# A DLRM tower: which blocks look up nine tables, a Gram cut in three parts between layer 1's chunks, and two tables split through PSUM

## The chip, the cores and the metric

The kernel runs on one core of one Trainium2 chip. The metric is the device time of one execution in microseconds (us), as the median of several executions.

## The reference

For each of 2048 samples, 26 embedding rows of 128 words are taken from 26 tables by the sample's ids. With the sample's dense vector these are 27 items. The features are the dense vector, the 26 products of dense vector and embedding, and the 325 products of each pair of embeddings. Then come three layers:

```
e = stack([tbl_f[ids[:, f]] for f in range(26)], axis=1)
sd = einsum('bfd,bd->bf', e, dense);  ss = einsum('bfd,bgd->bfg', e, e)
h = concat([dense, sd, ss[:, iu, ju], dense], axis=1)
h = maximum(h @ W_top1 + b_top1, 0)      # 607 -> 512
h = maximum(h @ W_top2 + b_top2, 0)      # 512 -> 256
y = h @ W_top3                           # 256 -> 1
```

Ten of the tables have 1000 rows; the others have up to 125000.

## The kernel before

The samples are 16 tiles of 128 (N = 16), two tiles to a block (T = 2), eight blocks (S = 8). Tile t of block s is written (s, i) with i = t mod 2.

**Two ways to an embedding.** The ten small tables (LOOKED) can be looked up on TensorE: VectorE compares the ids with row numbers (`compare_ids`, L594) and makes a one-hot matrix for a pair of tables in one of three buffers; TensorE multiplies the table with it (`look_up`, L353 and L355). To keep float32 accuracy each table is held as a high part and a low part, so one table costs 8 matmuls with `table_hi` and 8 with `table_lo`, 256 columns each. All other tables are gathered by GpSimd: one indirect DMA per table and tile brings 128 rows into `rows[i]` (L328), 16 tables in four quads of four, and TensorE turns each quad by four transposes (`turn(s, i, k)`, L388). A buffer `rows[i]` is used again two tiles later, quad by quad, once its `turn` is done.

**The tenth table.** Its rows can come either way. In block 0 tables 8 and 9 are gathered (`gather_extra`, L307) and turned (`turn_extra`, L362). In the blocks with s < TEN = 5 table 9 is gathered, by two more indirect DMAs, into `last_rows`; in blocks 5 to 7 it is looked up. So block 0 looks up eight tables, blocks 1 to 4 nine, blocks 5 to 7 ten.

**The split of the tables, in block 0 (once).** ScalarE writes the rounded table to `table_hi` (L481), VectorE subtracts it from the raw table to give `table_lo` (`table_low`, L579). For tables 0 to 7 ScalarE first writes one more rounded copy into PSUM (`hi_for_low`, L480), and VectorE subtracts that one; the two copies are in the Gram's banks `gm` and in `mx_banks`, in turn. For tables 8 and 9 VectorE subtracts `table_hi` itself, which is in SBUF. After table 7 VectorE clears `gm` (L639), and between tables 8 and 9 it adds two weight blocks that are in SBUF (L643).

**A tile.** ScalarE copies lookups and turned rows out of PSUM into `eT` (L489, L500). `gram(s, i)` multiplies the 27 items of each of the tile's 128 samples with themselves: 128 small products into `gm`, 27 columns each; a float32 product shows as two matmuls in the trace, so 256 (L400). VectorE transposes them and packs 351 features (`features`, L599 to L616), TensorE turns these (`turn_feats`, L410), and `layer1` makes four chunks of 128 outputs, each two matmuls on the dense vector (L418) and six on the features (L423). Chunks 0 and 1 go to one half of `mx`, 2 and 3 to the other; ScalarE takes them out as h1a and h1b (L513). `layer2` (L433) waits for them, and VectorE ends the tile (`last_layer`, L624, L627).

**Order.** Each engine follows a list written by hand. TensorE runs a hardware loop over the blocks; its order in a block is: lookups of pairs 0 to 3 with `turn_feats` of the block before and `turn(s, 0, 0..2)` between them; `last_pair`; `turn(s, 0, 3)`; `layer1` of the previous block's second tile; `gram(s, 0)`; `turn(s, 1, 0)` and `(s, 1, 1)`; `layer2` of that tile; `turn(s, 1, 2)`; `turn_feats` of the first tile; `turn(s, 1, 3)`; `layer1` of the first tile; `gram(s, 1)`; `layer2`. After the loop come `turn_feats`, `layer1` and `layer2` of tile 15. GpSimd's queue holds the gathers of all tiles in order; the two of `gather_extra` stand ahead of the fourth quad of a block's first tile. SP issues the ids, the dense vectors, the tables and the weights.

Of the kernel before, what the change touches and what calls it, by code (L numbers as in the profile page):

```python
# [44 lines left out]
def dlrm_tower_kernel(nc, dense_columns, ids, id_columns, tables, W_top1, b_top1, W_top2, b_top2, W_top3, y):  # L45
    fp32 = mybir.dt.float32
    fp32r = mybir.dt.float32r
# [26 lines left out]
    NM0 = 8  # L74
    TEN = 5
    PAIRS, PAIRS0 = NM // 2, NM0 // 2
# [3 lines left out]

    RAW_AT = (0, 1, 2, 0, 1, 2, 0, 1, 2, 0)
    RAW_COUNT = [RAW_AT[:j + 1].count(RAW_AT[j]) for j in range(NM)]
    order = slot_order(F)
# [31 lines left out]
    with ctx:  # L115
# [175 lines left out]
        def _(pool):  # L291
# [6 lines left out]
            def gather_extra(s):  # L298

                if s > 0:  # L300

                    pool.wait_ge(looked_up, PAIRS * s)
                    pool.sem_inc(pool_steps, 1)
                for h in range(0 if s == 0 else 1, 2):
                    for i in range(T):
                        f = LOOKED[NM0 + h]
                        pool.indirect_dma_start(  # L307
                            extra[h][:, i, :], None, tables[f],
                            bass.IndirectOffsetOnAxis(ids_sb[:, T * s + i, f:f + 1], 0)
                        ).then_inc(extra_in, 16)  # L310

            for t in range(N):
# [3 lines left out]
                for k in range(FILLS):  # L316
                    if t % T == 0 and k == FILLS - 1 and t < T * TEN:
                        if t == 0:
                            pool.wait_ge(ids_in, 16)
                            pool.sem_inc(pool_steps, 1)  # L320
                        gather_extra(t // T)
# [12 lines left out]
        def _(pe):  # L334
# [30 lines left out]
            def last_pair(s):  # L365

                q = PAIRS - 1
                pe.wait_ge(looked_copied, PAIRS * s + q)
                with pe.If(s > 0):
                    pe.wait_ge(onehot_ok[q % HOT], VC * len(range(q % HOT, PAIRS, HOT)) * s + VC * (q // HOT + 1))  # L370
                    pe.wait_ge(hi_ok, NM)
                    pe.wait_ge(lo_ok, NM)
                    look_up(q, 0)
                with pe.If(s < 1):
                    pe.wait_ge(extra_in, 16 * 2 * T)
                    turn_extra(q, 0)
                with pe.If(s > TEN - 1):
                    look_up(q, 1).then_inc(looked_up, 1)
                with pe.If(s < TEN):
                    pe.wait_ge(extra_in, 16 * T * s + 16 * 2 * T)  # L380
                    turn_extra(q, 1).then_inc(looked_up, 1)

# [7 lines left out]

            def gram(s, i):

                pe.wait_ge(looked_copied, PAIRS * s + PAIRS + 1)
                pe.wait_ge(turned_copied, T * FILLS * s + FILLS * i + FILLS + 1)
                pe.wait_ge(dense_copied, T * s + i + 1)
                pe.wait_ge(gram_turned, T * s + i + 1)
                for at in range(GT):
                    for c in range(GS):
                        items = eT[:, P * i + GT * c + at, 0:ITEMS]
                        last_mm = pe.matmul(gm[SLOT * c:SLOT * c + ITEMS, at, 0:ITEMS], items, items,  # L400
                                            start=True, stop=True)
                last_mm.then_inc(gram_done, 1)

# [8 lines left out]

            def layer1(t, i):

                pe.wait_ge(h2_taken, t + 1)
                for m in range(M1):
                    out = mx[1 - m // 2]
# [19 lines left out]
            def any_block(s):  # L437
# [7 lines left out]
                last_pair(s)  # L445
                turn(s, 0, FILLS - 1)
                with pe.If(s > 0):
                    layer1(T * s - 1, 1)
                gram(s, 0)
                turn(s, 1, 0)  # L450
# [8 lines left out]
                pe.wait_ge(w1_in, 16)  # L459
                layer1(T * s, 0)  # L460
                gram(s, 1)
                pe.wait_ge(w2_in, 16)
# [5 lines left out]
            turn_feats(N - 1, 1)  # L468
            layer1(N - 1, 1)
            layer2(N - 1)  # L470

        @block.scalar
        def _(act):
            def table_high(j):
                act.wait_ge(raw_in[RAW_AT[j]], 16 * RAW_COUNT[j])
                if j < NM0:
                    if j >= 2:

                        act.wait_ge(lo_ok, j - 1)
                    act.activation(hi_for_low[j % 2].bitcast(fp32r), raw_table(j), ACT.Copy).then_inc(hi_for_low_ok, 1)  # L480
                act.activation(table_hi[:, j, :, :].rearrange("p c d -> p (c d)"), raw_table(j),  # L481
# [89 lines left out]
        def _(dve):  # L571
            def table_low(j):
                if j < NM0:
                    dve.wait_ge(hi_for_low_ok, j + 1)
                    high = hi_for_low[j % 2]
                else:
                    dve.wait_ge(hi_ok, j + 1)
                    high = table_hi[:, j, :, :].rearrange("p c d -> p (c d)").bitcast(fp32)
                dve.tensor_tensor(table_lo[:, j, :, :].rearrange("p c d -> p (c d)"), raw_table(j), high,  # L579
                                  ALU.subtract).then_inc(lo_ok, 1)  # L580
# [123 lines left out]
```

## Time and profile before

| | |
|---|---|
| median of 3 runs | 365.65 us (365.32 to 367.21) |
| the profiled execution's own time | 365.62 us |
| its span, first to last instruction | 363.4 us |
| mean granted TensorE clock over the span | 0.991 of full speed |
| gathers on GpSimd | 256 into `rows`, 10 into `last_rows`, 2 into `gram_i` |

The span is what the profile shows; the 2.2 us beside it lie around the first and last instruction. Engines are PE (TensorE's matmuls), PEld (its weight loads), DVE (VectorE), ACT (ScalarE), POOL (GpSimd) and SP.
### The profile page before, as it was taken

What the parts mean: (1) busy time and instruction counts of PE and PEld (TensorE: products, weight loads), DVE (VectorE), ACT (ScalarE), POOL (GpSimd) and SP (SyncE); (2) the same over time, 40 slices, a digit from 0 to 9 for tenths busy, and PEclk for the clock granted to TensorE, in tenths of its full rate; (3) what the DMA queues carried; (4) which work ended last, traced back from release to release, by engine and by line L of the source; (5) the groups of instructions that cost most, each with busy time, mean ns of one, the idle gap of its engine ahead of it and who ended that gap; (6) DMA issues with size and microseconds to landing.
All of it is one profiled execution on the core that took longest, in us unless ns stands there. A gap on an engine that the chain in (4) does not pass through costs nothing.

```text
span 363.4 us, 14159 instructions
## 1 busy us (share of the span) xinstructions
PE 322.5 (89%) x6236; PEld 305.6 (84%) x6236; DVE 261.7 (72%) x500; ACT 111.0 (31%) x219; POOL 255.9 (70%) x275
## 2 busy tenths in 40 slices
PE   0465876999999999999799997999999999999996
PEld 0454866999889978998689987999889998899985
DVE  3999868699749976698837976399467987492221
ACT  3658321123303322132312333122231323023331
POOL 5777777777777777777777777777777777777300
PEclk9999889999999999999999999999999999999999
DMA  5966843334332343133232442224331333311100
GB/s 208 314 224 200 269 117 88 83 92 111 80 87 84 92 107 88 56 104 102 70 93 58 103 116 70 74 80 112 90 87 52 113 95 77 87 57 51 36 0 3
DMA packets 20381, 36.63 MB, mean 101 GB/s; under 512 B 6253, under 2 KB 9197, under 8 KB 20364
## 3 DMA queue, kind: packets, MB, share of 16 engines
q1 hardware_dynamic: 11788, 18.85, 17.9%
q0 software_dynamic: 8576, 17.58, 17.6%
q8 instruction: 7, 0.11, 0.1%
q14 instruction: 10, 0.08, 0.1%
HBM read 36.40 MB, written 0.01 MB: 100 GB/s over the span
## 4 chain that ended last, share of the span: by engine, by line
POOL 39%; PE 37%; issue 13%; DVE 7%; DMA 2%; ACT 1%; POOLq 0%; SPq 0%; DVEq 0%
POOL rows L328 37%; PE lk L353 8%; PE lk L355 8%; PE mx L423 6%; PE gm L400 6%; DVE onehot L594 4%; PE mx L433 4%; PE tp L388 3%; POOL last_rows L307 2%; DVE table_lo L579 2%; PE mx L418 2%; DMA idb<-in_id_columns_dram 1%; DMA rows<-in_tbl_dram,ids_sb 1%; ACT eT L500 1%; ACT featsT L507 0%
## 5 line engine op out<-in xcount | busy, mean ns | idle before, releaser
L328 POOL DMA_INDIRECT rows<-in_tbl_dram,ids_sb x256 | 243.8, 952 | 79.5 <-issue 77.4
L594 DVE TENSOR_SCALAR onehot<-idb,row_of 128x513 fp32r<-128x513 int32 x312 | 205.9, 741 | 24.6 <-PE lk L355 18.5
L353 PE MATMUL lk<-onehot,table_hi 128*128 128x256 f32 x592 | 148.7, 291 | 21.8 <-DVE table_lo L579 21.8
L355 PE MATMUL lk<-onehot,table_lo 128*128 128x256 f32 x592 | 144.6, 284 | 0.0
L353 PEld LDWEIGHTS lk<-onehot,table_hi 128*128 128x128 f32 x592 | 113.8, 192 | 22.6 <-issue 22.4
L355 PEld LDWEIGHTS lk<-onehot,table_lo 128*128 128x128 f32 x592 | 113.7, 192 | 0.2
L489 ACT ACTIVATE eT<-lk 128x512 f32<-128x512 f32 x40 | 26.7, 668 | 142.5 <-PE lk L355 137.0
L599 DVE STREAM_TRANSPOSE gram_i<-gm 128x864 f32<-128x864 f32 x16 | 17.3, 1083 | 63.3 <-PE gm L400 63.3
L400 PE MATMUL gm<-eT 128*27 128x27 f32 x4096 | 52.8, 194 | 10.6 <-issue 4.3
L400 PEld LDWEIGHTS gm<-eT 128*27 128x27 f32 x4096 | 44.0, 104 | 19.8 <-issue 16.9
L423 PE MATMUL mx<-featsT,weights 117*128 117x128 f32 x384 | 54.2, 277 | 0.7 <-ACT featsT L507 0.2
L500 ACT ACTIVATE eT<-tp 128x512 f32<-128x512 f32 x64 | 39.0, 625 | 46.3 <-PE tp L388 42.6
L423 PEld LDWEIGHTS mx<-featsT,weights 117*128 117x128 f32 x384 | 48.4, 193 | 1.6 <-ACT featsT L507 1.6
L388 PE MATMUL tp<-ident,rows 128*128 128x128 f32 x256 | 38.1, 277 | 5.1 <-DMA rows<-in_tbl_dram,ids_sb 4.4
L388 PEld LDWEIGHTS tp<-ident,rows 128*128 128x128 f32 x256 | 29.7, 142 | 6.9 <-issue 4.8
L433 PE MATMUL mx<-weights,h1T 128*128 128x256 f32 x128 | 31.2, 386 | 0.0
L513 ACT ACTIVATE h1T<-mx,b 128x128 f32<-128x128 f32 x64 | 20.0, 363 | 36.6 <-PE mx L423 36.6
L433 PEld LDWEIGHTS mx<-weights,h1T 128*128 128x128 f32 x128 | 23.0, 190 | 3.0 <-ACT h1T L513 0.3
L418 PE MATMUL mx<-dT,weights 128*128 128x128 f32 x128 | 25.1, 277 | 0.0
L418 PEld LDWEIGHTS mx<-dT,weights 128*128 128x128 f32 x128 | 19.6, 193 | 0.1
L624 DVE TENSOR_TENSOR h<-mx,b 128x256 f32<-128x256 f32 x16 | 6.7, 420 | 9.5 <-PE mx L433 9.4
L307 POOL DMA_INDIRECT last_rows<-in_tbl_dram,ids_sb x10 | 9.4, 945 | 3.1 <-issue 3.1
(34 smaller groups left out, 100.4 us busy)
## 6 DMA issues: line engine op xcount, KB each, us to landing
idb<-in_id_columns_dram SPq DMA_DIRECT2D x39, 258.0 KB
weights<-in_tbl_dram SPq DMA_DIRECT2D x10, 512.0 KB, 5.2
rows<-in_tbl_dram,ids_sb POOLq DMA_INDIRECT x256, 2.5
dT<-in_r_dense_features_dram SPq DMA_DIRECT2D x16, 64.0 KB
weights<-in_W_top_dram SPq DMA_DIRECT2D x1, 702.0 KB
weights<-in_W_top_dram SPq DMA_DIRECT2D x1, 512.0 KB, 5.4
h1T<-in_W_top_dram SPq DMA_DIRECT2D x1, 256.0 KB, 8.9
weights<-in_W_top_dram SPq DMA_DIRECT2D x1, 256.0 KB, 3.4
```

The costliest lines, as they stand in the source:

```text
L328: pool.indirect_dma_start(rows[t % T][:, x - NM, :], None, tables[f], bass.IndirectOffsetOnAxis(ids_sb[:, t, f:f + 1], 0)).then_inc(rows_i ...
L353: pe.matmul(lk[q % 2][:, h, :], table_hi[:, j, c, :], onehot[q % HOT][:, c, BS * h:BS * h + BS], start=(c == 0), stop=False)
L355: last_mm = pe.matmul(lk[q % 2][:, h, :], table_lo[:, j, c, :], onehot[q % HOT][:, c, BS * h:BS * h + BS], start=False, stop=(c == VC - 1))
L388: last_mm = pe.transpose(tp[(FILLS * i + k) % 2][:, j, :], rows[i][:, x - NM, :], ident[:, :])
L400: last_mm = pe.matmul(gm[SLOT * c:SLOT * c + ITEMS, at, 0:ITEMS], items, items, start=True, stop=True)
L418: pe.matmul(out[:, m % 2, :], w1s[:, P * m:P * m + P], dT[:, i, :], start=True, stop=False)
L423: last_mm = pe.matmul(out[:, m % 2, :], w1[:, k, P * m:P * m + P], featsT[:, k, :], start=False, stop=(k == ZC - 1))
L433: last_mm = pe.matmul(mx[1][:, 0:M2, :].rearrange("p m b -> p (m b)"), h1T[:, k, :], w2[:, k, :], start=(k == 0), stop=(k == M1 - 1))
L489: act.activation(eT[:, :, 2 * q:2 * q + 2], lk[q % 2][:, :, :].rearrange("p f n -> p n f"), ACT.Copy).then_inc(looked_copied, 1)
L500: act.activation(eT[:, P * (t % T):P * (t % T) + P, quad[0]:quad[0] + len(quad)], tp[n % 2][:, 0:len(quad), :].rearrange("p f n -> p n f") ...
L513: last_op = act.activation(h1T[:, m, :], mx[i % 2][:, j, :], ACT.Relu, bias=b1[:, m:m + 1])
L594: dve.tensor_scalar(onehot[q % HOT][:, c, 0:IDP * IDW], idb[n % 2][:, :, 0:IDW], row_of[:, c:c + 1], None, ALU.is_equal).then_inc(onehot_o ...
```

## The change

Four things are edited.

- **Which blocks gather table 9.** TEN goes. Odd blocks (1, 3, 5, 7) gather it, even blocks from 2 on (2, 4, 6) look up ten tables. The gathers are as many as before, 12 of them extra; the lookups too. In GpSimd's queue the two extra gathers leave blocks 2 and 4 and come into 5 and 7. `gather_extra(s)` now waits for all lookups of block s - 2.
- **`last_pair`** has its conditions in another order; inside the branch for s > 0 is one on s % 2.
- **Gram and layer 1 interleaved.** `layer1` takes a list of chunks, `gram` a range. The order is chunks 0 and 1, Gram 0 to 12, chunk 2, Gram 12 to 22, chunk 3, Gram 22 to 32 (a unit of the range is four products, eight matmuls in the trace). For a block's first tile each `layer1` stands in a branch of its own on s > 0, three where there was one.
- **Tables 8 and 9 split through PSUM.** ScalarE writes the extra copy for them too, both into `mx_banks`, and VectorE subtracts that one. ScalarE now waits for `table_low(7)` ahead of table 8 and for `table_low(8)` ahead of table 9.

```diff
-    TEN = 5
+    LOW_AT = (0, 1, 0, 1, 0, 1, 0, 1, 1, 1)
...
-                    pool.wait_ge(looked_up, PAIRS * s)
+                    pool.wait_ge(looked_up, PAIRS * max(s - 2, 0) + PAIRS)
...
-                    if t % T == 0 and k == FILLS - 1 and t < T * TEN:
+                    if t % T == 0 and k == FILLS - 1 and (t == 0 or t // T % 2 == 1):
...
+                with pe.If(s < 1):
+                    pe.wait_ge(extra_in, 16 * 2 * T)
+                    turn_extra(q, 0)
+                    turn_extra(q, 1).then_inc(looked_up, 1)
                 with pe.If(s > 0):
...
                     look_up(q, 0)
-                with pe.If(s < 1):
-                    pe.wait_ge(extra_in, 16 * 2 * T)
-                    turn_extra(q, 0)
-                with pe.If(s > TEN - 1):
-                    look_up(q, 1).then_inc(looked_up, 1)
-                with pe.If(s < TEN):
-                    pe.wait_ge(extra_in, 16 * T * s + 16 * 2 * T)
-                    turn_extra(q, 1).then_inc(looked_up, 1)
+                    with pe.If(s % 2 > 0):
+                        pe.wait_ge(extra_in, 16 * s + 16 * (2 * T + 1))
+                        turn_extra(q, 1).then_inc(looked_up, 1)
+                    with pe.If(s % 2 < 1):
+                        look_up(q, 1).then_inc(looked_up, 1)
...
-                for at in range(GT):
+                for at in range(begin, end):
...
                 with pe.If(s > 0):
-                    layer1(T * s - 1, 1)
-                gram(s, 0)
+                    layer1(T * s - 1, 1, (0, 1))
+                gram(s, 0, 0, 12)
+                with pe.If(s > 0):
+                    layer1(T * s - 1, 1, (2,))
+                gram(s, 0, 12, 22)
+                with pe.If(s > 0):
+                    layer1(T * s - 1, 1, (3,))
+                gram(s, 0, 22, GT)
...
-                layer1(T * s, 0)
-                gram(s, 1)
+                layer1(T * s, 0, (0, 1))
+                gram(s, 1, 0, 12)
+                layer1(T * s, 0, (2,))
+                gram(s, 1, 12, 22)
+                layer1(T * s, 0, (3,))
+                gram(s, 1, 22, GT)
...
-                if j < NM0:
-                    if j >= 2:
-                        act.wait_ge(lo_ok, j - 1)
-                    act.activation(hi_for_low[j % 2].bitcast(fp32r), raw_table(j), ACT.Copy).then_inc(hi_for_low_ok, 1)
+                if j >= 2:
+                    act.wait_ge(lo_ok, j - 1 if j < NM0 else j)
+                act.activation(hi_for_low[LOW_AT[j]].bitcast(fp32r), raw_table(j), ACT.Copy).then_inc(hi_for_low_ok, 1)
...
-                else:
-                    dve.wait_ge(hi_ok, j + 1)
-                    high = table_hi[:, j, :, :].rearrange("p c d -> p (c d)").bitcast(fp32)
```

## Rows read from the trace of the kernel before

**Rows 1.** the page's first part: busy time, share of the span, instructions.

```profile
PE 322.5 (89%) x6236; PEld 305.6 (84%) x6236; DVE 261.7 (72%) x500; ACT 111.0 (31%) x219; POOL 255.9 (70%) x275
```

**Rows 2.** GpSimd's timeline (start, length, instruction, idle before): first gather, last gather.

```profile
3.37 1.10 POOL L328 DMA_INDIRECT rows<-in_tbl_dram,ids_sb  x1 [1.79 <-DMA ids_sb<-in_ids_dram]
...
338.90 0.94 POOL L328 DMA_INDIRECT rows<-in_tbl_dram,ids_sb  x1 [0.30 <-issue]
```

**Rows 3.** the list of waits: how often gathers waited for TensorE (total, times, longest).

```profile
POOL rows L328 <- PE tp L388: 0.3, 1, 0.3
```

**Rows 4.** the chain that ended last, at the last gather of block 4.

```profile
218.95 2.43 DMA rows<-in_tbl_dram,ids_sb
```

**Rows 5.** TensorE's timeline: turn(s, 1, 3) of blocks 1, 3, 4, 6, 7, layer 1 behind.

```profile
95.80 0.60 PE L388 MATMUL tp<-ident,rows 128*128 128x128 f32 x4
...
179.14 0.63 PE L388 MATMUL tp<-ident,rows 128*128 128x128 f32 x4 [2.67 <-DMA rows<-in_tbl_dram,ids_sb]
...
221.52 0.63 PE L388 MATMUL tp<-ident,rows 128*128 128x128 f32 x4 [1.75 <-DMA rows<-in_tbl_dram,ids_sb]
...
222.21 0.83 PE L423 MATMUL mx<-featsT,weights 117*128 117x128 f32 x6
...
304.82 0.60 PE L388 MATMUL tp<-ident,rows 128*128 128x128 f32 x4
...
345.24 0.60 PE L388 MATMUL tp<-ident,rows 128*128 128x128 f32 x4
...
346.17 0.94 PE L423 MATMUL mx<-featsT,weights 117*128 117x128 f32 x6
```

**Rows 6.** groups of instructions by form: GpSimd's gathers into rows.

```profile
L328 POOL DMA_INDIRECT rows<-in_tbl_dram,ids_sb x256 | 243.8, 952 | 79.5 <-issue 77.4 <-DMA ids_sb<-in_ids_dram 1.8 <-PE tp L388 0.3
```

**Rows 7.** TensorE's timeline: two neighbouring matmuls of a lookup.

```profile
105.79 0.28 PE L353 MATMUL lk<-onehot,table_hi 128*128 128x256 f32 x1
105.91 0.28 PE L355 MATMUL lk<-onehot,table_lo 128*128 128x256 f32 x1
```

**Rows 8.** TensorE's timeline: a Gram of block 5, and block 7's first Gram.

```profile
255.90 4.11 PE L400 MATMUL gm<-eT 128*27 128x27 f32 x256
...
339.53 2.34 PE L400 MATMUL gm<-eT 128*27 128x27 f32 x256
```

**Rows 9.** weight loads inside a Gram of block 1.

```profile
100.27 0.96 PEld L400 LDWEIGHTS gm<-eT 128*27 128x27 f32 x104
101.39 0.29 PEld L400 LDWEIGHTS gm<-eT 128*27 128x27 f32 x21 [0.16 <-issue]
```

**Rows 10.** GpSimd's timeline in block 0.

```profile
37.23 1.94 POOL L328 DMA_INDIRECT rows<-in_tbl_dram,ids_sb  x1 [0.30 <-issue]
39.47 0.94 POOL L328 DMA_INDIRECT rows<-in_tbl_dram,ids_sb  x1 [0.31 <-issue]
40.72 1.53 POOL L328 DMA_INDIRECT rows<-in_tbl_dram,ids_sb  x1 [0.30 <-issue]
```

**Rows 11.** VectorE's timeline over the same stretch.

```profile
34.90 1.22 DVE L579 TENSOR_TENSOR table_lo<-weights,mx 128x1024 fp32r<-128x1024 f32 x1
...
37.14 1.21 DVE L579 TENSOR_TENSOR table_lo<-weights,table_hi 128x1024 fp32r<-128x1024 f32 x1
39.61 0.69 DVE L643 TENSOR_TENSOR weights<-weights,h1T 128x512 f32<-128x512 f32 x1 [1.25 <-DMA weights<-in_W_top_dram]
40.22 1.22 DVE L579 TENSOR_TENSOR table_lo<-weights,table_hi 128x1024 fp32r<-128x1024 f32 x1
```

**Rows 12.** ScalarE's timeline: the copy of block 0's fourth lookup.

```profile
41.85 0.65 ACT L489 ACTIVATE eT<-lk 128x512 f32<-128x512 f32 x1 [2.01 <-PE lk L355]
```

**Rows 13.** TensorE's timeline: the second Gram of block 0.

```profile
62.97 0.84 PE L400 MATMUL gm<-eT 128*27 128x27 f32 x77 [2.90 <-issue]
```

**Rows 14.** two stretches of block 0: busy time of PE, PEld, DVE, ACT, POOL; granted clock.

```profile
34.10:37.50 3.40, 1.24 (x10) 1.27 (x11) 3.19 (x4) 1.45 (x3) 2.48 (x4) 1.00 0.46 116
37.50:40.90 3.40, 3.40 (x19) 3.40 (x18) 2.15 (x3) 1.06 (x1) 2.79 (x3) 0.51 0.77 268
```

More of the change, by code:

```diff
@@ L389, in turn, with gram @@
                 last_mm.then_inc(turned, 1)
[L391 to L396, printed above, removed]
-                for at in range(GT):
+            def gram(s, i, begin, end):
+                if begin == 0:
+                    pe.wait_ge(looked_copied, PAIRS * s + PAIRS + 1)
+                    pe.wait_ge(turned_copied, T * FILLS * s + FILLS * i + FILLS + 1)
+                    pe.wait_ge(dense_copied, T * s + i + 1)
+                    pe.wait_ge(gram_turned, T * s + i + 1)
+                for at in range(begin, end):
                     for c in range(GS):
@@ L401, in gram @@
                                             start=True, stop=True)
-                last_mm.then_inc(gram_done, 1)
+                if end == GT:
+                    last_mm.then_inc(gram_done, 1)
             def turn_feats(t, i):
@@ L411, in turn_feats, with layer1 @@
                 last_mm.then_inc(mx_filled, 1)
-            def layer1(t, i):
-                pe.wait_ge(h2_taken, t + 1)
-                for m in range(M1):
+            def layer1(t, i, chunks):
+                if 0 in chunks:
+                    pe.wait_ge(h2_taken, t + 1)
+                for m in chunks:
                     out = mx[1 - m // 2]
@@ L468, in _ @@
             turn_feats(N - 1, 1)
-            layer1(N - 1, 1)
+            layer1(N - 1, 1, range(M1))
             layer2(N - 1)
@@ L572, in table_low @@
             def table_low(j):
-                if j < NM0:
-                    dve.wait_ge(hi_for_low_ok, j + 1)
-                    high = hi_for_low[j % 2]
-                else:
-                    dve.wait_ge(hi_ok, j + 1)
-                    high = table_hi[:, j, :, :].rearrange("p c d -> p (c d)").bitcast(fp32)
-                dve.tensor_tensor(table_lo[:, j, :, :].rearrange("p c d -> p (c d)"), raw_table(j), high,
+                dve.wait_ge(hi_for_low_ok, j + 1)
+                dve.tensor_tensor(table_lo[:, j, :, :].rearrange("p c d -> p (c d)"), raw_table(j), hi_for_low[LOW_AT[j]],
                                   ALU.subtract).then_inc(lo_ok, 1)
```

## The prediction, made blind

> **What bounds the kernel now.** The page's busy shares come first [rows 1]: TensorE 89%, VectorE 72%, GpSimd 70%. They point at TensorE, and they mislead, because the issue part of a gather is not counted as busy. So the second view is GpSimd's own timeline. The first gather starts at 3.37 and the 268th at 338.90 [rows 2]: (338.90 - 3.37) / 267 = 1.257 us from one to the next, of which 0.95 is busy [rows 6]. In between the idle time is the queue's own, 0.3 us a gather put down to issue [rows 6]; one gather waited for TensorE, 0.3 us too [rows 3]. So GpSimd's queue is full from start to end. From block 4's last gather at 218.95 [rows 2, 4] to the last one are 96 gathers in 119.95 us, 1.2495 each; that is its undisturbed pace. The first 171 steps took 215.58 instead of 171 x 1.2495 = 213.66, so 1.9 us were lost there.
>
> The third view is TensorE's timeline at `turn(s, 1, 3)`, which needs the last gather of a block [rows 5]. A gather lands 2.43 us after its start [rows 4], and in block 4 the transposes start 221.52 - 221.38 = 0.14 later. There and in block 3 the row says that TensorE waited for the DMA, 1.75 and 2.67 us. In the last block it did not: the earliest possible start was 338.90 + 2.43 + 0.14 = 341.47, the actual one 345.24. So up to block 4 GpSimd sets the pace, in the last three blocks TensorE does, and it falls 3.77 us behind the gathers.
>
> The reason is in the sizes. A block with ten lookups takes TensorE (304.82 - 221.52) / 2 = 41.65 us [rows 5]. GpSimd needs 32 x 1.2495 = 39.98. The tenth lookup is 16 matmuls, 0.12 apart [rows 7], 1.9 us; in its place stand two transposes, 0.22 (four take 345.68 - 345.24 = 0.44 ahead of layer 1). So a nine-table block is about 41.65 - 1.9 + 0.2 = 39.95 for TensorE, and GpSimd needs 34 x 1.2495 = 42.48. Nine tables are GpSimd's blocks, ten TensorE's, and the kernel has them in two clusters.
>
> From 345.24 to the end of the span at 363.4 is a tail of 18.16 us: the last tile's layer 1, Gram, features, layers.
>
> **The change part by part.**
>
> *Alternating blocks.* The gathers and lookups stay as many, so neither engine's sum changes; what goes is the mismatch. Over two blocks GpSimd needs 82.46, TensorE 81.60 even with nothing else changed. Take this effect alone, all else as before. Block 1's last transposes come at 95.80 [rows 5]. Adding 41.65 and 39.95 in turn gives 137.45, 177.40, 219.05, 259.00, 300.65 and, for block 7, 340.6. The gathers of blocks 2 to 6 would be there in time (block 5's, the 202nd, 3.37 + 201 x 1.2495 + 1.9 + 2.57 = 259.0, just so); the last one's 341.47 is later than 340.6. So this part alone takes the end of TensorE's queue from 345.24 to 341.47, all 3.77 us. Any cut in TensorE's own time only makes it wait longer for GpSimd.
>
> The moved waits cost nothing: `gather_extra(3)` waits for block 1's lookups, 40 us old by then, and behind it nothing stands still; the extra rows of block 7 are gathered twenty gathers ahead of the last. The SP queue issues the same DMAs in the same order, and `last_pair` has two more transposes only as code for block 0.
>
> *The Gram in three parts.* A Gram is 256 matmuls. In block 5 it takes 4.11 us; the first of block 7, at 339.53, when the last gather has been issued, takes 2.34 [rows 8]. So 1.77 us of a Gram go to something that is there while gathers run. The weight loads show it: 104 run without a gap in 0.96 us, then 21, then more such pieces, each behind 0.16 to 0.20 us of idle put down to issue [rows 9]. TensorE eats a stock of about a hundred issued products and is then fed too slowly. Parts of 96, 80 and 80 matmuls with a chunk of 8 large ones between them (six plus two, 0.9 us) give the issuer time. Between gain nothing and the full 1.77, I take 1.5 a Gram, 3.0 a block, since 96 is just under the 104 that ran free. For the total it is worth almost nothing: it is hidden under GpSimd. In the tail the Gram is already at its fast pace. Gram and layer 2 are not delayed by the new order: in the tail two chunks, 1.8 us, still stand between `turn` and Gram, against ScalarE's two copies of 0.6 and 0.4; h1b has the last part and four matmuls of layer 2, some 1.5, against 0.75. If that cover were gone a tile would pay a few tenths.
>
> *Tables 8 and 9 through PSUM.* The two gathers that lasted 1.94 and 1.53 instead of 0.94 [rows 10] begin just before or inside VectorE's subtractions with both operands in SBUF (37.14 to 38.35, 40.22 to 41.44), and end about 0.8 after them; table 7's subtraction from PSUM costs VectorE the same 1.22 [rows 11] and lengthens none. Excess 1.00 + 0.59 = 1.59. It should go. But L643, also two operands in SBUF, 39.61 to 40.30, lengthened nothing because its neighbour had begun at 39.47, before it; with the earlier gathers 1.0 sooner one starts at about 39.7, inside it, and may wait 0 to 0.6. I take 0.3, so 1.3 is saved; ends 1.0 and 1.6. Because the queue never runs dry, all of it reaches the last gather. ScalarE pays two more copies of 1.0 and waits for VectorE, to about 40.8; its next work, the fourth lookup's copy, starts at 41.85 after 2.01 idle [rows 12], so that is covered by about 1 us. VectorE's own order keeps its times: it clears `gm` until 37.2, and the new copy is ready at about 37.2.
>
> *The tail.* Waiting for the last gather lets ScalarE finish `featsT` first. Layer 1's feature matmuls came 0.93 after the transposes in block 7, 0.69 in block 4 [rows 5], which had waited in this way: 0.24 saved.
>
> Sum at full clock: 345.24 - (341.47 - 1.3) = 5.07, plus 0.24, is 5.3. The span's own execution took 365.62 (0.03 under the median): 365.6 - 5.3 = 360.3.
>
> *The price of waiting.* With 3.0 off a block TensorE is ready for `turn(7, 1, 3)` early. `turn(7, 1, 2)` follows its own gather, four gathers or 5.0 us sooner; with 0.44 for it and 0.33 for `turn_feats`, some 4.2 us idle remain ahead of the last transposes. In block 0 the clock fell to 0.51 for 37.5 to 40.9, behind a stretch in which TensorE was busy 1.24 of 3.40 us [rows 14]; after the waits of 2.67 and 1.75 us it did not. 4.2 is on the side of the first. In a stretch of 3.4 us at half clock at most 1.7 of work is lost, and part may fall in the idle time itself. Bounds 0 and 1.7, I take 1.1: 360.3 + 1.1 = 361.4. The Trainium skill ("TensorE: Matmul & The Clock Gate", Part 1: The HAM clock gate) says likewise that the array idles back to 1.2 GHz and returns to 2.4 GHz once busy; by that rule the tail pays once, and speeding up TensorE ahead of a wait can cost time. The trace of block 0 agrees.
>
> **The rivals.**
>
> 1. *Likeliest: GpSimd sets the end, and TensorE starts its tail partly at half clock.* 361.4, its own range 360.6 to 362.2. Chance 0.50.
> 2. *GpSimd sets the end, clock full.* 360.3. For it: two waits left the clock alone. Against: both were shorter. 0.24.
> 3. *The Gram doesn't shorten.* The change then does not do what it says. TensorE reaches the last transposes at 340.6 against 340.17; no idle time, no clock loss, no 0.24: 365.6 - (345.24 - 340.6) = 361.0. 0.08.
> 4. *The gathers are lengthened as before,* since what holds them is some other trait of the subtraction, or L643 takes the place. +1.3 on case 1: 362.7. 0.08.
> 5. *Slower: TensorE's code is fetched anew in each pass.* In block 0, the first pass, TensorE stood 2.90 us inside its second Gram for issue [rows 13]; no later pass shows that. If the larger loop body with four more branches brings one such stall in each Gram, a pass pays 5.8 and, with 3.0 saved, 2.8 net; seven passes make 340.6 + 19.6 = 360.2 for the last transposes against 345.24, and 380.6 for the total. It decides from a net 0.66 us a pass (345.24 - 340.6 over seven), for then TensorE is as late as before. Against it: the body grows by two transposes and some branches in over 750 matmuls. The Trainium skill ("Runtime: NRT & Kernel Launch", Instruction fetch mechanics) says that a taken branch whose target is outside what is held has to wait for a fetch; by that rule the loop's own jump back should already stall in the kernel before, and the trace shows none of it from block 1 on. 0.06.
> 6. *Small losses eat the gain,* such as copies that come late for the earlier Grams, to within 0.5% of before. 0.04.
>
> **How the numbers follow.** The predicted time is case 1's, 361.4. Cases 1 to 4 hold 0.90 and reach from about 359.9 (case 2 with 1.6 saved) to 362.9; that is the range, with some of their own spread outside. About 0.5% (1.8 us) is what a measurement of this kernel can tell from no change. Faster by more needs less than 363.8: cases 1 to 4 but for a hundredth, 0.89. Same: 0.05. Slower: 0.06.
>
> **What would show it.** In the changed kernel's trace: the last gather starts at about 337.6 (338.90 less 1.3), with at most one gather of block 0 over 1.2 us; TensorE waits for the DMA ahead of `turn(s, 1, 3)` in blocks 3, 5 and 7, most in 7; a Gram with its chunks spread in it has 2.3 to 2.6 us of its own; the granted clock has a half-speed stretch near 340; ten-table blocks take TensorE some 38.7 us of work. It would be wrong if the last transposes start without a wait later than 342, if GpSimd shows waits for TensorE, or if Grams of later blocks hold gaps of microseconds.

## The result

The changed kernel is slower: 368.12 us median of 20 runs (366.3 to 370.02) against 365.52 (364.66 to 367.59), ratio 1.0064 with a 95% interval of 1.0048 to 1.0079. The prediction was 361.4, faster by 1.1%.

The profiled execution took 367.62 us, its span is 365.4. The page's first part, beside [rows 1]: TensorE has 8.7 us more of busy time with the same number of instructions, 6236; the other engines are within 2 us of what they had.

```profile
span 365.4 us, 14183 instructions
## 1 busy us (share of the span) xinstructions
PE 331.2 (91%) x6236; PEld 310.6 (85%) x6236; DVE 261.4 (72%) x500; ACT 113.0 (31%) x221; POOL 254.0 (70%) x275
```

GpSimd's timeline, beside [rows 2, 10]: first gather, the place in block 0 where two had been long, last gather.

```profile
3.44 1.10 POOL L329 DMA_INDIRECT rows<-in_tbl_dram,ids_sb  x1 [1.86 <-DMA ids_sb<-in_ids_dram]
...
37.31 0.94 POOL L329 DMA_INDIRECT rows<-in_tbl_dram,ids_sb  x1 [0.30 <-issue]
...
41.05 0.94 POOL L329 DMA_INDIRECT rows<-in_tbl_dram,ids_sb  x1 [0.31 <-issue]
...
337.12 0.94 POOL L329 DMA_INDIRECT rows<-in_tbl_dram,ids_sb  x1 [0.30 <-issue]
```

This part came as forecast. The last gather starts at 337.12 instead of 338.90, 1.78 us earlier, and none in block 0 is longer than usual.

TensorE's timeline at `turn(s, 1, 3)` of blocks 1, 2, 3, 6 and 7, beside [rows 5]:

```profile
97.76 0.49 PE L391 MATMUL tp<-ident,rows 128*128 128x128 f32 x3
...
140.27 0.49 PE L391 MATMUL tp<-ident,rows 128*128 128x128 f32 x3
...
181.47 0.60 PE L391 MATMUL tp<-ident,rows 128*128 128x128 f32 x4
...
306.67 0.49 PE L391 MATMUL tp<-ident,rows 128*128 128x128 f32 x3
...
346.58 0.60 PE L391 MATMUL tp<-ident,rows 128*128 128x128 f32 x4
...
347.51 0.94 PE L429 MATMUL mx<-featsT,weights 117*128 117x128 f32 x6
```

No row has a wait for gathers in its brackets any more. In block 7 the last gather has landed at 337.12 + 2.43 = 339.55, and the transposes start at 346.58, 7 us later. TensorE sets the end alone. The way there, against before:

| | before | after | |
|---|---|---|---|
| to block 1's last transposes | 95.80 | 97.76 | +1.96 |
| from there to block 7's | 249.44, with 4.42 of waits for gathers | 248.82, none | -0.62 |
| from there to the end of the span | 18.21 | 18.87 | +0.66 |

The middle line hides the main loss. Without its waits the kernel before needs 245.0 for these six blocks, with the same three nine-table and three ten-table blocks; the changed one needs 248.8. So TensorE lost 3.8 us there, 0.66 in the tail, and 2.0 in block 0, and the 4.4 of waits are gone.

The stretch behind `featsT` of block 1's first tile, TensorE's timeline (a row merges neighbours of one kind; the two L424 and six L429 are a chunk), shows the new order:

```profile
100.44 1.57 PE L404 MATMUL gm<-eT 128*27 128x27 f32 x96
101.94 0.49 PE L424 MATMUL mx<-dT,weights 128*128 128x128 f32 x2
102.27 0.83 PE L429 MATMUL mx<-featsT,weights 117*128 117x128 f32 x6
103.03 1.42 PE L404 MATMUL gm<-eT 128*27 128x27 f32 x80
104.37 0.49 PE L424 MATMUL mx<-dT,weights 128*128 128x128 f32 x2
104.70 0.83 PE L429 MATMUL mx<-featsT,weights 117*128 117x128 f32 x6
105.46 1.11 PE L404 MATMUL gm<-eT 128*27 128x27 f32 x80
```

The three parts take 1.50, 1.34 and 1.04 us to the next instruction, 3.88 together. The whole Gram at the same place took 3.46 before. (This is one of the tiles that lose most; all are counted below.) Its weight loads, beside [rows 9]:

```profile
100.44 1.03 PEld L404 LDWEIGHTS gm<-eT 128*27 128x27 f32 x83
101.68 0.23 PEld L404 LDWEIGHTS gm<-eT 128*27 128x27 f32 x13 [0.20 <-issue]
101.94 0.30 PEld L424 LDWEIGHTS mx<-dT,weights 128*128 128x128 f32 x2
```

The gap of 0.20 put down to issue is still there, after 83 loads.

### The profile page after: what moved, and what is told of

It reads as the page before. It is cut to its first block, busy times and chain, and to the rows that moved or that the text cites. A ratio compares the mean times of both kernels' runs of the same rounds, so it can differ in the third digit from the quotient of the medians.

```text
span 365.4 us, 14183 instructions
## 1 busy us (share of the span) xinstructions
PE 331.2 (91%) x6236; PEld 310.6 (85%) x6236; DVE 261.4 (72%) x500; ACT 113.0 (31%) x221; POOL 254.0 (70%) x275
## 4 chain that ended last, share of the span: by engine, by line
PE 82%; DVE 9%; ACT 3%; issue 3%; DMA 2%; SPq 0%; DVEq 0%
PE lk L354 17%; PE lk L356 17%; PE gm L404 15%; PE mx L429 12%; PE mx L439 8%; PE tp L391 7%; DVE onehot L605 6%; PE mx L424 5%; DVE table_lo L590 2%; ACT eT L516 1%; DMA idb<-in_id_columns_dram 1%; DMA weights<-in_tbl_dram 1%; PE mx L415 1%; ACT featsT L523 1%; DVE gram_i L610 0%
## 5 line engine op out<-in xcount | busy, mean ns | idle before, releaser
L404 PE MATMUL gm<-eT 128*27 128x27 f32 x4096 | 57.4, 194 | 10.6 <-issue 6.2
L404 PEld LDWEIGHTS gm<-eT 128*27 128x27 f32 x4096 | 46.4, 105 | 21.8 <-issue 12.9
L429 PE MATMUL mx<-featsT,weights 117*128 117x128 f32 x384 | 54.3, 277 | 1.0 <-ACT featsT L523 0.2
L429 PEld LDWEIGHTS mx<-featsT,weights 117*128 117x128 f32 x384 | 48.0, 191 | 2.6 <-ACT featsT L523 2.5
L424 PE MATMUL mx<-dT,weights 128*128 128x128 f32 x128 | 27.9, 300 | 0.0
L424 PEld LDWEIGHTS mx<-dT,weights 128*128 128x128 f32 x128 | 19.2, 190 | 1.2
L635 DVE TENSOR_TENSOR h<-mx,b 128x256 f32<-128x256 f32 x16 | 6.8, 423 | 11.2 <-PE mx L439 11.1
```

The costliest lines, as they stand in the source:

```text
L424: pe.matmul(out[:, m % 2, :], w1s[:, P * m:P * m + P], dT[:, i, :], start=True, stop=False)
L429: last_mm = pe.matmul(out[:, m % 2, :], w1[:, k, P * m:P * m + P], featsT[:, k, :], start=False, stop=(k == ZC - 1))
```

## The experiments

The theory after this trace, **A**: cutting the Gram costs TensorE time at each switch to and from layer 1's large matmuls, more than it saves in gaps; the other two edits work as forecast. The rival, **R**: block 0's loss (the new order of `last_pair`, code that arrives late) is the cause, and the parts are neutral.

**The changes one by one.** Four kernels against the same runs of the kernel before (365.38).

*Gram whole again, the rest changed:*

```diff
-                    layer1(T * s - 1, 1, (0, 1))
-                gram(s, 0, 0, 12)
...
-                gram(s, 0, 22, GT)
+                    layer1(T * s - 1, 1, range(M1))
+                gram(s, 0, 0, GT)
...
+                layer1(T * s, 0, range(M1))
+                gram(s, 1, 0, GT)
```

> The changed kernel with layer 1 and Gram whole again, as before; alternating blocks and the PSUM split stay. Theory A (each switch between layer 1's large matmuls and the Gram's small ones costs TensorE, 0.64 us a tile in the last block where no gather runs, and that is more than the parts save): TensorE catches up, the last transposes start at 339.7 to 341 with a wait for the gathers ahead of them, the tail is 18.0 instead of 18.8, and the time is 360 to 361.5. Rival R (the loss is block 0's: TensorE stands 4.16 and 2.07 us inside the first Gram and runs at half clock for 10.2 us because of the changed order of last_pair, and the parts of the Gram are neutral): block 0 stays as long, and the time stays above 364.

Measured: 363.16 (361.28 to 363.57), ratio 0.9924 with an interval of 0.9898 to 0.995. So the parts alone turn a gain of 2.2 us into a loss of 2.6. TensorE's last transposes of blocks 1, 2 and 7:

```profile
98.10 0.60 PE L391 MATMUL tp<-ident,rows 128*128 128x128 f32 x4
...
139.45 0.60 PE L391 MATMUL tp<-ident,rows 128*128 128x128 f32 x4
...
342.80 0.60 PE L391 MATMUL tp<-ident,rows 128*128 128x128 f32 x4
```

A holds: 244.70 for six blocks instead of 248.82, with block 1's end no earlier (98.10). R falls as the main cause. But A's own number, 360 to 361.5, was missed too: the last transposes came without a wait, 3 us behind the gathers, because block 0 took 2.3 more than before.

*Only the Gram in parts, the rest as before* (the same lines, the other way round, on the kernel before):

```diff
-                    layer1(T * s - 1, 1)
-                gram(s, 0)
+                    layer1(T * s - 1, 1, (0, 1))
+                gram(s, 0, 0, 12)
...
+                gram(s, 1, 22, 32)
```

> The kernel before with only the Gram cut in parts. Theory A: layer 1 and Gram of a tile together take longer in every block, some 0.4 us with gathers and 0.64 without; the last transposes come 3 to 5 us later than 345.2 and the tail is 0.6 longer, so 368 to 371. Rival R: 365 to 366.5, since last_pair is as before and block 0 with it.

Measured: 369.05 (368.26 to 369.88 in five runs; a sixth took 417.19 at a mean granted clock of 0.756 and is left out), ratio 1.0099 (1.0073 to 1.0125), as theory A expected. Block 7's last transposes come at 348.01, 2.8 us later than before (3 to 5 expected). `last_pair` is the old one here, and block 1's last transposes still come at 97.55, so its new order is not what lengthens block 0.

*Only tables 8 and 9 through PSUM:*

```diff
-                if j < NM0:
-                    if j >= 2:
-                        act.wait_ge(lo_ok, j - 1)
-                    act.activation(hi_for_low[j % 2].bitcast(fp32r), ...)
+                if j >= 2:
+                    act.wait_ge(lo_ok, j - 1 if j < NM0 else j)
+                act.activation(hi_for_low[LOW_AT[j]].bitcast(fp32r), ...)
```

> The kernel before with only tables 8 and 9 split through PSUM. No gather of block 0 is longer than 1.2 us and the gathers come 1.6 to 1.8 us earlier from there; blocks 3 and 4 wait for gathers, so TensorE gets it all at block 4 and keeps it: 363.7 to 364.3. If TensorE alone set the end, 365.5.

Measured: 364.05 (363.67 to 366.55), ratio 0.9968 (0.9945 to 0.9991), as expected. The last gather starts at 337.46. GpSimd's and VectorE's timelines show what the prediction had as 0 to 0.6 us for the weight addition:

```profile
39.76 0.94 POOL L329 DMA_INDIRECT rows<-in_tbl_dram,ids_sb  x1 [0.30 <-issue]
41.01 1.35 POOL L329 DMA_INDIRECT rows<-in_tbl_dram,ids_sb  x1 [0.30 <-issue]
```

```profile
40.85 0.70 DVE L638 TENSOR_TENSOR weights<-weights,h1T 128x512 f32<-128x512 f32 x1 [1.81 <-DMA weights<-in_W_top_dram]
```

A gather that starts at 41.01, inside the addition of two operands in SBUF (40.85 to 41.55), lasts 1.35 instead of 0.94; the subtractions from PSUM before and behind it lengthen none.

*Only the alternating blocks* (with `last_pair`'s new order):

```diff
-                    if t % T == 0 and k == FILLS - 1 and t < T * TEN:
+                    if t % T == 0 and k == FILLS - 1 and (t == 0 or t // T % 2 == 1):
```

> The kernel before with only the alternating blocks (last_pair's new order with them). If blocks of TensorE keep 41.65 and 40.0 us, the last transposes start at 341.5 with or without a short wait, against 345.2, and the time is 361.5 to 362.5. Rival R (the new order of last_pair makes block 0 longer by some 3 us): the last transposes come at 343 to 345 and the time is 363.5 to 366.

Measured: 362.8 (361.46 to 364.07), ratio 0.9928 (0.9901 to 0.9955), 0.3 above the expected 361.5 to 362.5 and below R's 363.5 to 366. Its profiled execution took 361.59. TensorE's last transposes and GpSimd's last gather:

```profile
341.47 0.63 PE L390 MATMUL tp<-ident,rows 128*128 128x128 f32 x4 [0.35 <-ACT eT L502]
```

```profile
338.81 0.94 POOL L328 DMA_INDIRECT rows<-in_tbl_dram,ids_sb  x1 [0.30 <-issue]
```

The blind working had 341.47 for the last transposes with this part alone. That the hundredths agree is luck: the last gather has landed at 341.24, and the row names a ScalarE copy as what came last, so gathers and TensorE ended together within 0.3 us.

**What the gathers do to a Gram.** Two kernels leave out all gathers from tile 2 on (rows of tiles 0 and 1 are used again), one with the Gram whole, one in parts:

```diff
-            for t in range(N):
+            for t in range(T):
...
-                pe.wait_ge(rows_in[i][k], 16 * QUAD * s + 16 * QUAD)
+                pe.wait_ge(rows_in[i][k], 16 * QUAD)
```

> The changed kernel with the Gram whole, and with the gathers of tiles 2 to 15 and of the odd blocks' tenth table left out (the rows of tiles 0 and 1 are used again). Theory A says the gathers hold up the Gram's issue: every Gram from block 1 on takes 2.3 us, layer 1 and Gram together 6.0 to 6.3. If the gaps inside a Gram come from something else, such as the supply of instructions, Grams stay at 3.5 to 4.1.

> The changed kernel with the same gathers left out. Theory A: each tile's layer 1 and Gram take 6.6 and 7.0 us, 0.65 more than whole, in every block, as in the last block of the changed kernel; this is the price of two more changes between large and small matmuls. If that 0.65 is a matter of the last block alone, tiles of earlier blocks show 6.0 to 6.3.

Measured, one run each: 344.02 whole and 353.12 in parts. The two Grams at block 2, whole:

```profile
128.18 2.34 PE L404 MATMUL gm<-eT 128*27 128x27 f32 x256
...
138.34 2.33 PE L404 MATMUL gm<-eT 128*27 128x27 f32 x256
```

and the first of them in parts, from its first matmul to its last group:

```profile
127.74 1.00 PE L404 MATMUL gm<-eT 128*27 128x27 f32 x96
128.68 0.49 PE L424 MATMUL mx<-dT,weights 128*128 128x128 f32 x2
129.00 0.83 PE L429 MATMUL mx<-featsT,weights 117*128 117x128 f32 x6
129.76 0.87 PE L404 MATMUL gm<-eT 128*27 128x27 f32 x80
130.56 0.49 PE L424 MATMUL mx<-dT,weights 128*128 128x128 f32 x2
130.89 0.83 PE L429 MATMUL mx<-featsT,weights 117*128 117x128 f32 x6
131.65 0.87 PE L404 MATMUL gm<-eT 128*27 128x27 f32 x80
```

Both expectations hold. Whole Grams are 2.3 us in every block from 1 on. In parts, layer 1 and Gram take 6.62 us instead of 5.96 for a first tile, and 6.96 instead of 6.30 for a second, in all 14 tiles of blocks 1 to 7. The rows show where the 0.66 goes: the parts last 0.94, 0.80 and 0.84 to the next instruction, 2.58 instead of 2.30; behind each part the features follow 0.32 after the chunk's first matmul, not 0.22; and each chunk's last matmuls end a little later ahead of a Gram. That is 0.33 for one more excursion. Over 14 tiles 0.66 makes 9.2 us, and the spans of the two kernels differ by 9.1.

*Two parts instead of three* (the second tile's lines; the first tile's likewise):

```diff
-                layer1(T * s, 0, (0, 1))
-                gram(s, 1, 0, 12)
...
+                layer1(T * s, 0, (0, 1, 2))
+                gram(s, 1, 0, 16)
+                layer1(T * s, 0, (3,))
+                gram(s, 1, 16, 32)
```

> The changed kernel with the Gram in two parts instead of three (0 to 16 behind chunk 2, 16 to 32 behind chunk 3). Theory A, a price for each excursion: half of 0.65 in the last block, 6.3 and 6.6 us for layer 1 and Gram, tail some 18.4, and a time between the two, 365 to 366.5. If one interruption already costs all, or the third part does, it lies at 368 or at 363.

Measured: 361.78 (360.9 to 362.84), ratio 0.9882 (0.9843 to 0.9922). The expected 365 to 366.5 was missed. The size of one excursion is as expected: in block 7's second tile, with no gathers, layer 1 and Gram take 6.63, where whole takes 6.30 and three parts 6.96:

```profile
344.63 1.27 PE L404 MATMUL gm<-eT 128*27 128x27 f32 x128
345.83 0.49 PE L424 MATMUL mx<-dT,weights 128*128 128x128 f32 x2
346.15 0.83 PE L429 MATMUL mx<-featsT,weights 117*128 117x128 f32 x6
346.92 1.27 PE L404 MATMUL gm<-eT 128*27 128x27 f32 x128
```

(The second part ends with layer 2, at 348.12.) Beside gathers two parts cost almost nothing: layer 1 and Gram of the 12 tiles of blocks 1 to 6 take 91.8 us here, 90.9 with the Gram whole, 94.9 with three parts, so 0.07 and 0.34 a tile. The six blocks as a whole take 246.63 here, 244.70 with the Gram whole, 248.82 with three parts, and block 0 was short, block 1's last transposes at 94.42. The six blocks vary by more than the tiles explain: five kernels with whole Grams and three blocks of either kind take 244.7 to 246.3 (waits for gathers taken off), three with all Grams in three parts 248.8 to 250.5. The two groups don't meet, but two parts can't be told from whole by this measure.

*Parts in one tile only.* The first kernel makes the second tile's Gram whole, the second one the first tile's, in the same manner:

```diff
-                layer1(T * s, 0, (0, 1))
-                gram(s, 1, 0, 12)
...
-                gram(s, 1, 22, GT)
+                layer1(T * s, 0)
+                gram(s, 1)
```

> The changed kernel with parts only for a block's first tile (the one whose chunks stand in branches). The traces so far have layer 1 and Gram of a first tile at 7.6 in parts and 7.5 whole, of a second tile at 8.4 and 7.6. If this is the tile and not chance, seven blocks lose 0.1 to 0.2 each here and the tail keeps its 18.2: 363 to 364.5. If the two tiles share the loss equally, it lies halfway between 363.2 and 368.1, at 365.6.

> The changed kernel with parts only for a block's second tile (no branches among its chunks). By the traces: seven times 0.8 and 0.65 in the tail, of which the wait for gathers had covered nothing in the kernel with whole Grams: 367 to 369. Halfway rival: 365.6.

Measured: first tile 367.26 (365.07 to 369.75), second tile 364.19 (363.53 to 366.85). Both expectations failed. The loop and the tail had the expected order: six blocks take 246.62 with first-tile parts and 250.16 with second-tile parts, 0.3 and 0.9 a block more than 244.70, the tail 18.2 and 18.9. In the second tile the parts save almost nothing: the gaps between its weight loads in blocks 1 to 6 cost 1.31 us a tile in parts and 1.34 whole, in the first tile 1.10 and 1.31. But block 0 decided: block 1's last transposes come at 101.77 in the one and 93.20 in the other. TensorE has no slack against the gathers in either, so a late block 0 stays in the time. That was R's half of the truth.

**Block 0.** TensorE's timeline of the changed kernel's first Gram, beside [rows 13], and the clock there (busy time of PE, PEld, DVE, ACT, POOL; then granted clock):

```profile
43.12 1.93 PE L404 MATMUL gm<-eT 128*27 128x27 f32 x123 [1.35 <-ACT eT L516]
49.22 1.96 PE L404 MATMUL gm<-eT 128*27 128x27 f32 x120 [4.16 <-issue]
53.25 0.40 PE L404 MATMUL gm<-eT 128*27 128x27 f32 x13 [2.07 <-issue]
```

```profile
42.00:46.10 4.10, 1.81 (x123) 1.54 (x124) 4.10 (x8) 0.89 (x2) 2.89 (x4) 1.00 0.91 293
46.20:56.40 10.20, 5.11 (x146) 4.61 (x146) 3.86 (x12) 1.26 (x2) 7.76 (x9) 0.50 0.37 99
```

TensorE stands 4.16 and 2.07 us with nothing that the profile shows it to wait for. From 46.2 on, inside the first of the two stands, the granted clock is at half for 10.2 us, of which TensorE is busy 5.11. By the trace's records of instruction transfers (16 KB each), the second one starts at 46.4 here, at 46.5 to 46.9 in the three other kernels with three parts in the first tile, and at 43.4 in the kernel before, but also at 47.1 in one with whole Grams and shorter code (nine tables everywhere, below). Does that hang on the parts or on where the code lies?

```diff
             pe.wait_ge(ident_ok, 1)
+            for _ in range(32):
+                pe.transpose(lk[0][:, 0, 0:P], ident[:, :], ident[:, :])
```

> The changed kernel with 32 more transposes on TensorE ahead of its loop, in time in which it is idle: all code behind them stands 64 instructions later. If block 0's stand (4.16 and 2.07 us inside the first Gram, and the half clock for 10.2 us behind it) hangs on where the code's fetched pieces begin, block 1's last transposes move from 97.8 to 95 or less, or to over 99. If it hangs on the parts, they stay at 97 to 98.

> The changed kernel with the Gram whole and the same 32 transposes ahead of the loop. If the place of the code counts, block 1's last transposes leave 98.1, earlier or later by 2 us, and the time goes with them one to one from 363.2, down to the gathers' bound (last gather 337.2 + 2.6 + tail 17.9 + 2.2 outside the span = 359.9).

Measured: in parts 366.47 (one run; the changed kernel's runs were 366.3 to 370.02), whole 361.31 (361.17 to 361.43), ratio 0.9892 (0.9867 to 0.9917). Block 1's last transposes come at 95.27 instead of 97.76 and at 94.76 instead of 98.10; the second transfer now starts at 40.6 and 41.6. The first Gram of the kernel in parts has one gap of microseconds left instead of two:

```profile
50.08 0.77 PE L404 MATMUL gm<-eT 128*27 128x27 f32 x45 [3.45 <-issue]
```

So with the 32 transposes block 1's end comes 2.5 and 3.3 us earlier. That the place of the code does it is not shown: the transposes also shift the phases in which the clock is low. The half-clock stretch of 10.2 us stayed in the one kernel, at 45.1, and with whole Grams one of 10.2 us came at the same place, where there had been two of 3.4. Also, each reading is from one trace, and runs of the changed kernel differ by 3.7 us among themselves; 366.47 lies inside their range. Nor did the time follow one to one: with whole Grams block 7's last transposes come at 341.05 instead of 342.80, 1.75 earlier, as the six blocks took 246.29 instead of 244.70. As to the parts: block 0's first Gram took 9.2 to 11.1 us in the four kernels with three parts in the first tile and the code unmoved, and 5.4 to 7.9 in all others. But block 1's end does not follow, 95.6 to 101.8 there against 93.2 to 98.9.

**The price of waiting.** No kernel so far made TensorE wait long for the last gather. One with nine tables in every block came near:

```diff
                     with pe.If(s % 2 < 1):
-                        look_up(q, 1).then_inc(looked_up, 1)
+                        for i in range(T):
+                            last_mm = pe.transpose(lk[q % 2][:, 1, P * i:P * i + P], ident[:, :], ident[:, :])
+                        last_mm.then_inc(looked_up, 1)
```

> The changed kernel with the Gram whole, and in the even blocks from 2 on the tenth lookup left out (two transposes of the identity stand in its place), so that TensorE has some 1.7 us less in three blocks and must wait for gathers. The last transposes then start at 339.6 to 339.9 behind a wait of 2 to 4 us. The prediction's price of waiting: the clock falls to half for 3.4 us near 340 and the tail takes 19 to 19.6. Rival: the clock stays full and the tail is 17.9.

Measured: 359.67 (one run), last transposes at 339.63 behind 0.56 us, tail 17.87 at full clock. The expected wait of 2 to 4 us did not come, as block 0 ended late again (98.93), so this decided nothing. The next one leaves out, beside that, all other lookups of the last pair from block 1 on:

```diff
-                    look_up(q, 0)
+                    for i in range(T):
+                        pe.transpose(lk[q % 2][:, 0, P * i:P * i + P], ident[:, :], ident[:, :])
```

> The changed kernel with the Gram whole, and with the last pair's lookups left out in every block from 1 on (transposes of the identity stand in their place): TensorE has 1.7 us less a block than with nine tables and 3.4 less than with ten, so it must wait some 4 us for gathers in each block. The prediction's term for waiting: behind the wait ahead of the last transposes at 339.7 the clock is at half for 3.4 us, and the tail is 18.9 to 19.6. Rival: waits of 4 us leave the clock at full speed, and the tail is 17.9.

Measured: 363.29 (one run). TensorE's timeline at the last transposes, and three stretches around them (columns as above):

```profile
340.33 1.09 PE L394 MATMUL tp<-ident,rows 128*128 128x128 f32 x4 [3.34 <-DMA rows<-in_tbl_dram,ids_sb]
341.21 0.63 PE L427 MATMUL mx<-dT,weights 128*128 128x128 f32 x2
341.64 1.49 PE L432 MATMUL mx<-featsT,weights 117*128 117x128 f32 x6
```

```profile
335.00:339.60 4.60, 1.99 (x13) 1.61 (x11) 1.31 (x9) 1.22 (x3) 2.84 (x3) 1.00 0.24 57
339.70:346.40 6.70, 6.07 (x29) 6.10 (x30) 0.00 (x0) 1.55 (x4) 0.00 (x0) 0.50 0.00 0
346.50:350.00 3.50, 3.50 (x267) 3.32 (x266) 0.24 (x1) 0.63 (x2) 0.00 (x0) 1.00 0.00 0
```

Behind a wait of 3.34 us the clock is at half for 6.7 us of work, and the tail is 361.1 - 340.33 = 20.8 instead of 17.87: 2.9 lost. With less work for TensorE in every block this kernel is 3.6 us slower than the nine-table one. The same happened, for 3.4 us, behind waits of 2.00 and 2.39 us in blocks 3 and 5, where the gathers hid it; behind the 2.67 of [rows 5] it had not.

## Why the prediction was wrong

**GpSimd's queue.** Right. It runs dry in no kernel that has all gathers, and in the changed kernel the last gather starts 1.78 earlier (1.3 forecast, ends 1.0 and 1.6, so just outside; a lone gather of 1.16 in block 3 was not repeated, which is 0.2 of it). Over all traces it starts at 336.94 to 338.08 with the PSUM split and at 338.04 to 338.90 in the three without. What lengthens a gather is a VectorE operation with both operands in SBUF. The weight addition cost a gather 0.2 to 0.5 in five kernels with the split and nothing in the others, inside the forecast's 0 to 0.6. The Trainium skill ("SBUF — State Buffer", SBUF: two separate sides) says that VectorE and GpSimd share a port pair as an exclusive lock, also when VectorE has two SBUF inputs against a GpSimd operation that reads SBUF, and that whichever starts first gets it for the whole instruction. The gathers agree: 1.94 and 1.53 with SBUF operands, 0.94 with PSUM, and 0.94 for the one that had started before the addition [rows 10, 11]. VectorE's side doesn't show it: that addition, begun while a gather ran, took its usual 0.69. In the changed kernel the split gains nothing, as TensorE was last: with whole Grams it took 363.16, the alternation alone 362.8.

**Alternating blocks.** Right, with its sum: last transposes at 341.47 worked out and seen; its terms make 365.6 - 3.77 - 0.24 = 361.6, and that profiled execution took 361.59. The median, 362.8, is 1.2 over it. What the sum lacked is probably block 0's spread, which the kernel before can hide behind its waits for gathers in blocks 3 and 4 and this one cannot; only one of its executions has a trace, so this is not shown.

**The Gram in three parts.** This step failed: "Between gain nothing and the full 1.77, I take 1.5 a Gram", and "for the total it is worth almost nothing: it is hidden under GpSimd". Two mistakes stand behind it. First, the sum had no price for an excursion to small matmuls and back, and the bound was set at zero without a reason that excludes a loss. The price is 0.33 us for each, 0.66 a tile, and the trace of before held a part of it: in block 7 the last six feature matmuls of layer 1 start 0.76 us ahead of the Gram, and 0.67 ahead of the next chunk. Second, the "stock of about a hundred issued products" was read off one row. With the gathers of the same stretch and one more piece of loads beside [rows 9], it looks different:

```profile
99.99 0.94 POOL L328 DMA_INDIRECT rows<-in_tbl_dram,ids_sb  x1 [0.30 <-issue]
101.24 0.94 POOL L328 DMA_INDIRECT rows<-in_tbl_dram,ids_sb  x1 [0.30 <-issue]
...
101.88 0.57 PEld L400 LDWEIGHTS gm<-eT 128*27 128x27 f32 x56 [0.20 <-issue]
```

The loads resume at 101.39 and 101.88, 0.15 and 0.64 us after a gather's start. The same holds in the 12 Grams of blocks 1 to 6. Each gather has two such moments: the last load before the gap starts 0.1 us ahead of the gather's start or 0.34 after it, and the next load comes mostly 0.23 to 0.31 us later. Of the moments in the first 0.3 us of a Gram or part, none of 6 left a gap before and 3 of 15 after; of the later ones all 60 and 44 of 46. The 104 loads that ran free had met one such moment in their first 0.1 us and no other for 0.8. Parts of 0.7 to 0.85 us are too long to slip through.

The sum closes against the kernel with whole Grams and the same blocks. Its gaps cost 1.32 us a tile, those of the changed kernel 0.99: 0.33 saved, 0.66 paid. Layer 1 and Gram of the 12 tiles rose from 90.9 to 94.9 us, 0.34 a tile. (The kernel before had 90.5: its gaps cost 1.38, but in three tiles layer 1 did not wait 0.37 for `featsT`.) Why a gather stalls TensorE's weight loads at two moments is open, and so is why a switch of sizes costs 0.33; that it is the gather is shown, as without gathers no such gap is left.

**What hid it.** "Any cut in TensorE's own time only makes it wait longer for GpSimd" was right, and its reverse was not priced. The margin between the two ends was 341.47 - 340.6, with the PSUM split -0.4: TensorE was already last. Each added microsecond went straight to the end, seven blocks long. The slower rival had exactly this form and this point of decision, a net 0.66 us a pass, and the measured 3.8 to 4.1 over six passes, 0.63 to 0.68 each, is at it; but it named another mechanism, code fetched anew in each pass, which the traces don't show beyond block 0, and it got 0.06.

**Block 0.** It had no term. It cost 2.0 us in the changed kernel's trace, and block 1's last transposes come from 93.2 to 101.8 in the kernels here. The rule cited in the prediction ("Runtime: NRT & Kernel Launch", Instruction fetch mechanics, of the Trainium skill) is that a taken branch to code outside what is held must wait for a fetch. The traces show something else: in the first pass TensorE stands up to 4.6 us inside runs of small matmuls, in the changed kernel 123 matmuls into the Gram and 27 behind the nearest branch, and from block 1 on the loop's jump back shows no such stand. The two stands of the changed kernel end 2.8 and 2.6 us after a transfer of instructions began (46.4 and 50.7), so late code is the likely cause; it was not tested apart from the clock.

**The price of waiting.** It never fell due in the changed kernel. As a term it was too small: 1.1 taken, 1.7 as the bound, 2.9 measured behind 3.34 us of wait. The bound assumed a single stretch of 3.4 us; the trace showed 6.7. By that, 360.3 + 2.9 makes some 363.2 for the forecast's own case, with Grams as short as it had them: the likeliest case was mis-sized too. This is an estimate from another kernel with a shorter wait than the forecast's 4.2.

Summed: 340.17 was forecast for the last transposes. Block 0 added 2.0 and six blocks 3.8 to 4.1 to TensorE's own 340.6, which makes 346.4 to 346.7; 346.58 was seen. The tail took 18.87, against 18.16 - 0.24 + 1.1 = 19.02 in the forecast: the saved 0.24 and the clock's 1.1 did not come, the 0.66 of the parts did. Together that is 6.3 over 361.4, or 367.7; the profiled execution took 367.62.

## What to carry to other kernels

When two engines end within a microsecond of each other, price every edit as if nothing hid it, and let the range of an unknown begin below zero. Before a long run of small matmuls is cut up to fill gaps, read what one switch costs (here 0.33 us), and what the gaps are tied to: a gap every 0.6 us is not escaped by pieces of 0.8. Change one thing at a time: two of the three edits here gain 2.2 us together, and the best complete version run, the changed kernel with whole Grams and 32 idle-time transposes ahead of TensorE's loop, takes 361.31, 1.1% under the kernel before.

## What the runs showed of the hardware

- Beside back-to-back gathers, a float32 Gram of 256 small matmuls takes 3.4 to 4.1 us instead of 2.3. The kernel with whole Grams took 344.02 without them and 363.16 with them.
- A wait of 3.3 us ahead of TensorE's last stretch cost 2.9 us in half clock: 6.7 us at 0.50.
- Float32 weight loads of a Gram stop twice for each gather, 0.23 to 0.31 us from load to load, and resume some 0.15 and 0.64 us after the gather's start; without gathers no such gap is left.
- One more switch from layer 1's matmuls of 128 columns to the Gram's of 27 and back costs 0.33 us.
- In a loop's first pass TensorE stood up to 4.6 us inside a run of small matmuls, and in no later pass. 32 transposes ahead of the loop moved block 1's end by 2.5 and 3.3 us in the traced executions; whether by the place of the code or by the clock is open.
